# Where ScalarE's silus stand in a selective scan, and where the x projection ends

### What is the reference?

```python
xz = einsum('blc,dc->bld', layernorm(groupnorm(x)), in_proj_w)   # 384 -> 2 x 768
xb, z = split(xz, 2)
xc = silu(causal_depthwise_conv(xb, conv_w) + conv_b)            # 4 taps
x_dbl = einsum('bld,ed->ble', xc, x_proj_w)                      # dt (24), B (16), C (16)
dt = softplus(dt_part @ dt_w.T + dt_b)
def step(h, inp):                                                # 4096 tokens, 16 states a channel
    dA  = exp(dt_t[:, :, None] * A[None])
    dBx = (dt_t * x_t)[:, :, None] * B_t[:, None, :]
    h = dA * h + dBx
    return h, einsum('bdn,bn->bd', h, C_t)
out = (y + xc * D) * silu(z) @ out_proj_w.T
```

### Which lines change?

Three blocks of silus a chunk stood at n = 0 of tiles 3, 4 and 5, each a silu of two tiles of xc and one of two tiles of z. They become four blocks at n = 11 of tiles 2 to 5, between the decays of states 14 and 15: xc and z of the first pair; xc of the second; xc of the third and z of the second; z of the third. The first 16 parts of the input projection end at g = 74 in place of 77; the three thirds of the x projection go from g = 78, 79, 83 to 75, 76, 77 and the copy to xd from 84 to 78; the last two parts (z) follow at 79 and 83 to 84, where the first waits for xd, since it writes the PSUM bank that xd is copied from. The stores of xc and z to DRAM are split accordingly, the store of B and C is issued ahead of the load of the next x, and ScalarE's second product with C goes from n = 12 to 11. Some slots of the next normalisation and of the scaling move by one to three states, and the dt projection in tile 5 from n = 5 to 4.

```diff
-TURN_STATE_AT, TIMES_CT_AT = (8, 10, 13), (8, 12, 14)
+TURN_STATE_AT, TIMES_CT_AT = (8, 10, 13), (8, 11, 14)
...
-VAR_AT, RSTD_AT, NORM_AT, LN_AFFINE_AT = 10, 11, (13, 15, 17), (14, 16, 18)
+VAR_AT, RSTD_AT, NORM_AT, LN_AFFINE_AT = 10, 11, (14, 15, 17), (15, 16, 18)
...
-IN_SLOTS = [g for g in range(22, 78) if g % NS >= QUIET]
-SILU_AT = (48, 64, 80)
-X_AT, COPY_X_AT, TURN_C_AT, COPY_CT_AT, SCALE_AT = (78, 79, 83), 84, 86, 91, (86, 89, 94)
+IN_SLOTS = [g for g in range(22, 75) if g % NS >= QUIET]
+LAST_Z_STEPS, LAST_Z_COPIES = ((79, 79, 79), (83, 83, 84)), (80, 84)
+X_AT, COPY_X_AT, TURN_C_AT, COPY_CT_AT, SCALE_AT = (75, 76, 77), 78, 86, 91, (89, 93, 94)
...
-DT_AT = (4, 4, 4, 4, 4, 5)
+DT_AT = 4
...
 def step_at(k, j):
+    if k >= 16:
+        return LAST_Z_STEPS[k - 16][j]
     before = sum(steps_of(n) for n in range(k)) + j
-    return IN_SLOTS[len(IN_SLOTS) * before // sum(steps_of(n) for n in range(18))]
+    return IN_SLOTS[len(IN_SLOTS) * before // sum(steps_of(n) for n in range(16))]
...
+SILU_X, SILU_Z = (1, 3, 4), (2, 5, 6)
...
                     if 2 <= d < 5 and q < NCH:
-                        store_silu(q, d - 2)
+                        store_x(q, d - 2)
+                        if d != 3:
+                            store_z(q, d // 2 - 1)
...
                         load_xj(q, 0)
+                        store_bc(q)
                         if q + 1 < NCH:
                             load_x(q + 1, q + 1)
-                        store_bc(q)
...
+                            if k == 2:
+                                store_z(q, 2)
...
+            def silus(q, d):
+
+                if d == 2:
+                    silu_x(q, 0)
+                    silu_z(q, 0)
+                elif d == 3:
+                    silu_x(q, 1)
+                elif d == 4:
+                    silu_x(q, 2)
+                    silu_z(q, 1)
+                else:
+                    silu_z(q, 2)
                 act.preload_act_table_set(EXP_LN)
...
                         if n == SUM_AFTER:
+                            if q < NCH and d >= 2:
+                                silus(q, d)
                             refill(m, SUM_AFTER + 1 + RD)
...
-                        if g in SILU_AT:
-                            silu(q, SILU_AT.index(g))
...
                     else:
                         pe.wait_ge(s_iev, q * 18 + k - 1)
+                    if k == 16:
+                        pe.wait_ge(s_xd, q + 1)
...
             def project_x(q, third):
 
                 if third == 0:
-                    pe.wait_ge(s_iev, q * 18 + 17 if q else ND)
-                pe.wait_ge(s_si, q * 6 + 2 * third + 1 if q else third + 1)
+                    pe.wait_ge(s_iev, q * 18 + 15 if q else ND)
+                pe.wait_ge(s_si, q * 6 + SILU_X[third] if q else third + 1)
```

More of the change, by code:

```diff
@@ L115, in step_at @@
 def step_at(k, j):
+    if k >= 16:
+        return LAST_Z_STEPS[k - 16][j]
     before = sum(steps_of(n) for n in range(k)) + j
-    return IN_SLOTS[len(IN_SLOTS) * before // sum(steps_of(n) for n in range(18))]
+    return IN_SLOTS[len(IN_SLOTS) * before // sum(steps_of(n) for n in range(16))]
 def copy_at(k):
+    if k >= 16:
+        return LAST_Z_COPIES[k - 16]
     return step_at(k, steps_of(k) - 1)
+SILU_X, SILU_Z = (1, 3, 4), (2, 5, 6)
 AFFINE_STEPS = 1 + 1 + 3 + 1 + 2
@@ L463, in store_x1, with store_x, store_z @@
                     sp.dma_start(x1_d[(i - 1) % NAT][(i - 1) // NAT], back).then_inc(s_os, 16)
-            def store_silu(q, k):
-                sp.wait_ge(s_si, q * 6 + 2 * k + 2)
+            def store_x(q, k):
+                sp.wait_ge(s_si, q * 6 + SILU_X[k])
                 sp.dma_start(xc_d[q, :, 2 * k:2 * k + 2, :], xc[:, 2 * k:2 * k + 2, :]).then_inc(s_xcs[k], 16)
+            def store_z(q, k):
+                sp.wait_ge(s_si, q * 6 + SILU_Z[k])
                 sp.dma_start(z_d[q, :, 2 * k:2 * k + 2, :], zt[:]).then_inc(s_zs[k], 16)
@@ L676, in copy_in, with silu_x, silu_z @@
                     nc.scalar.activation(zt[:, t % 2, :], src[:], ACT.Copy).then_inc(s_iev, 1)
-            def silu(q, k):
+            def silu_x(q, k):
                 act.wait_ge(s_iev, q * 18 + 6 * k + 4)
                 nc.scalar.activation(xc[:, 2 * k:2 * k + 2, :], xc[:, 2 * k:2 * k + 2, :], ACT.Silu).then_inc(s_si, 1)
+            def silu_z(q, k):
                 act.wait_ge(s_iev, q * 18 + 6 * k + 6)
                 nc.scalar.activation(zt[:], zt[:], ACT.Silu).then_inc(s_si, 1)
+            def silus(q, d):
[9 more added lines that the diff above has]
+                    silu_z(q, 2)
                 act.preload_act_table_set(EXP_LN)
@@ L1365, in turn_c @@
                 pe.wait_ge(s_xd, q + 1)
+                if q:
+                    pe.wait_ge(s_iev, q * 18 + 17)
                 for b in range(NT):
@@ L1416, in body @@
                         g = d * NS + n
-                        if n == DT_AT[d] and (d < ND - 1 or q < NCH):
+                        if n == DT_AT and (d < ND - 1 or q < NCH):
                             project_dt(*((i, d + 1) if d < ND - 1 else (q, 0)))
```

### Where does the old version spend its time?

How to read it: one execution, slowest core, us unless ns; L and a number is a source line. 1 busy time by engine, 2 the same in 40 slices (tenths; PEclk the granted TensorE clock), 3 DMA queues, 4 the chain that set the end, 5 groups by cost and what they waited for, 6 DMA issues and landing times. The chain is left out here.

```text
span 1726.9 us, 23759 instructions; the slowest of 8 cores (1710.9 to 1726.9 us)
## 1 busy us (share of the span) xinstructions
PE 1453.8 (84%) x7276; PEld 913.7 (53%) x7276; DVE 1480.1 (86%) x1757; ACT 1240.0 (72%) x3011; POOL 1349.4 (78%) x745
## 2 busy tenths in 40 slices
PE   1879997999889987998799879987998776659996
PEld 0336664565555545554455455555554555437763
DVE  5469888988899999998999899998999999974664
ACT  1477878679778986898689878987798777643421
POOL 0089897898889998999899989998899999950100
PEclk9877888788789999999899999998999887789998
DMA  7270118102440234113511351126111631110111
GB/s 236 75 213 25 37 38 250 45 13 74 129 147 32 73 111 160 37 54 96 188 44 38 90 210 43 37 87 213 43 38 69 213 107 36 50 55 19 36 36 42
DMA packets 40750, 152.89 MB, mean 89 GB/s; under 512 B 6613, under 2 KB 6837, under 8 KB 34222
## 3 DMA queue, kind: packets, MB, share of 16 engines
q1 hardware_dynamic: 40046, 148.22, 26.2%
q0 software_dynamic: 576, 3.15, 0.5%
HBM read 113.85 MB, written 35.13 MB: 86 GB/s over the span
## 5 line engine op out<-in xcount | busy, mean ns | idle before, releaser
L1158 POOL TENSOR_TENSOR dbx<-u,bb 128x1024 f32<-128x1024 f32 x384 | 904.4, 2367 | 15.6 <-issue 9.3
L753 ACT ACTIVATE p_da<-dt,neg_a 128x512 f32<-128x512 f32 x768 | 526.4, 688 | 16.2 <-DVE dt L989 6.7
L1015 DVE TENSOR_TENSOR_SCAN h<-p_da,state_h,dbx 128x512 f32<-128x512 f32 x384 | 484.6, 1268 | 51.7 <-ACT p_da L753 39.8
L1001 DVE TENSOR_TENSOR_SCAN p_da<-p_da,state_v,dbx 128x512 f32<-128x512 f32 x384 | 481.7, 1273 | 4.7 <-ACT p_da L753 2.9
L1169 POOL TENSOR_TENSOR hc_g<-h,cc 128x512 f32<-128x512 f32 x240 | 306.3, 1276 | 61.7 <-DVE h L1015 60.4
L1342 PE MATMUL p_yt<-ident,hc_v 128*128 128x128 f32 x1536 | 248.1, 294 | 30.5 <-DVE hc_v L1025 30.2
L1342 PEld LDWEIGHTS p_yt<-ident,hc_v 128*128 128x128 f32 x1536 | 198.0, 152 | 136.5 <-issue 95.3
L1254 PE MATMUL p_g<-xs,win 128*128 128x512 f32 x504 | 253.2, 628 | 3.3 <-ACT xc L672 3.3
L1025 DVE TENSOR_TENSOR hc_v<-cc,p_da 128x512 f32<-128x512 f32 x384 | 251.8, 666 | 4.8 <-PE p_yt L1342 4.8
L783 ACT ACTIVATE state_v<-p_da 128x1 f32<-128x1 f32 x384 | 65.4, 170 | 162.0 <-DVE hc_v L1025 161.5
L1250 PE MATMUL p_g<-xb,cdiag 128*128 128x512 f32 x336 | 173.8, 628 | 0.0
(11 more groups left out here) (180 smaller groups left out, 1946.3 us busy)
## 6 DMA issues: line engine op xcount, KB each, us to landing
bb<-bc_spill SPq DMA_DIRECT2D x32, 1024.0 KB, 16.5
cc<-bc_spill SPq DMA_DIRECT2D x16, 1024.0 KB, 12.1
xc_spill<-xc SPq DMA_DIRECT2D x24, 512.0 KB, 2.6
xj<-xc_spill SPq DMA_DIRECT2D x48, 256.0 KB, 4.3
zj<-z_spill SPq DMA_DIRECT2D x48, 256.0 KB, 4.1
z_spill<-zt SPq DMA_DIRECT2D x22, 512.0 KB, 4.0
cc<-bc_spill SPq DMA_DIRECT2D x8, 768.0 KB, 19.9
xc<-in_x SPq DMA_DIRECT2D x8, 768.0 KB, 12.3
```

The source lines that it names most:

```text
L753: nc.scalar.activation(p_da[ring_at(m, n) % RD][:], dt[:, d % 2, :], ACT.Exp, scale=neg_a[:, d, n:n + 1])\
L1001: nc.vector.tensor_tensor_scan(psum, psum, dbx[:, e % RB, :], state_v[:, d, k:k + 1], ALU.mult, ALU.add).then_inc(s_scan, 1)
L1015: nc.vector.tensor_tensor_scan(h[:, h_slot(m, n), :], psum, dbx[:, e % RB, :], state_h[:, d, k:k + 1], ALU.mult, ALU.add).then_inc(s_scan, 1)
L1158: nc.gpsimd.tensor_tensor(dbx[:, (m * NS + n) % RB:(m * NS + n) % RB + PB, :], both, bb[:, n:n + PB, :], ALU.mult)\
```

### What were the times without the change?

| | |
|---|---|
| time, median of 3 runs | 1715.89 us (1714.54 to 1716.33) |
| the profiled execution | 1728.69 us; span of the slowest core 1726.9 us |
| spans of the 8 cores | 1710.9 to 1726.9 us |
| busy share of the span | VectorE 86%, TensorE 84%, GpSimd 78%, ScalarE 72% |
| one silu block | table load 1.283, silu of xc 1.057, silu of z 1.040, table load 1.283 us, x21 |
| x projection, one third (two tiles) | 1.93 us on TensorE |
| ScalarE's copy to xd | 0.667 us, x8 |

### Faster or slower?

Run time went up by 1.9%.

The changed kernel is slower: the ratio to the kernel before is 1.0191 (95% interval 1.0123 to 1.0259), about 33 us on 1716. Its undisturbed runs took 1753.32 and 1755.82 us; the median of all six, 1793.38 us, holds runs in which one die was granted a lower clock, and the ratio leaves those out.

What follows compares the result with a forecast made beforehand. It took GpSimd to bound the kernel where the change acts. Gains of 15 and 3 us, less 9 for the z step ahead of the additions and 2 for state 15's late decay, gave 7 us gained: 1709 us (1693 to 1723).

Steps and rivals of the forecast that it cites:

- the strongest way to the other side: End of tile 4: z step's wait for xd holds additions, products, gate and turn over 4 us; 1723 us; slower overall 0.24.
- the bad case: Tile 5 loses more than it gains through the held additions, 1 us a chunk: 1723 us.
- the term of 1 to 1.5 us a chunk: Tiles 4 to 5: z step ahead of the last additions delays y's copy and state 5's scan; 9 us lost.
- The late decay of state 15: VectorE's scans: the late decay of state 15 was to cost 2 us in all.
- GpSimd as the limit: Tile with ScalarE's second silu block: GpSimd busy 29.64 of 29.80 us; removing VectorE's decay waits in tiles 2 to 4 worth about nothing.
- The gains foreseen: Tile 5: GpSimd's waits end with xd ready earlier, 15 us; tile 0: B and C reloaded earlier, 3 us.
- the 15 us: Tile 5: xd ready ahead ends GpSimd's waits for softplus exponential and dt, at most 2.2 us a chunk, 15 in 7.
- The 3 us for the gate in tile 0: Tile 0: reloading B and C earlier may remove VectorE's unattributed waits ahead of the gate, 7.1 us over 4; 3 counted.

### Why was the prediction wrong?

It forecast 1709 us (1693 to 1723), a little faster; the kernel became slower by a ratio of 1.0191.

**The main cause.** The change puts a step of the input projection (a z step, at n = 15 of tile 4) on TensorE in front of the additions of the products of states 13 to 15, and that step must wait for xd, the output of the x projection, because it writes the PSUM bank that xd is copied from. In one chunk of the trace TensorE waited 4.39 us there (28.5 us in seven chunks), worked 5.17 us, and only then added; VectorE waited 4.12 us for a product buffer and ScalarE 6.32 us to copy y. With nothing but the two last z steps moved behind those additions the kernel took 1717.33 us, a ratio of 1.0006 (0.9969 to 1.0044): all of the net loss is there.

**The step that failed.** What the prediction mis-sized is how far the held additions delay the work of tile 5. It saw that this z step holds back the additions, and named it as the strongest way to the other side. It estimated that ScalarE's copy of y comes about 4 us later, that the scan of state 5 in tile 5 then ends only 1 to 2 us later, and that this takes back 1 to 1.5 us a chunk (9 us); even the bad case was 1 us of net loss a chunk (1723 us). The traces give both delays, counted from VectorE's last addition of the softplus in tile 4. Before (core 3):

```profile
954.91 0.69 DVE L989 TENSOR_TENSOR dt<-dt,p_da 128x512 f32<-128x512 f32 x1
965.07 0.60 ACT L730 ACTIVATE yt_s<-p_yt 128x512 f32<-128x512 f32 x1 [0.92 <-PE p_yt L1342]
971.90 1.28 DVE L1015 TENSOR_TENSOR_SCAN h<-p_da,state_h,dbx 128x512 f32<-128x512 f32 x1 [2.10 <-ACT p_da L753]
```

Changed (core 4; the last row is the scans of states 4 and 5):

```profile
1147.35 0.69 DVE L1020 TENSOR_TENSOR dt<-dt,p_da 128x512 f32<-128x512 f32 x1
1165.88 0.60 ACT L761 ACTIVATE yt_s<-p_yt 128x512 f32<-128x512 f32 x1 [6.32 <-PE p_yt L1375]
1169.14 2.45 DVE L1046 TENSOR_TENSOR_SCAN h<-p_da,state_h,dbx 128x512 f32<-128x512 f32 x2
```

The copy of y starts 18.5 us after that addition in place of 10.2: 8.4 us later and not 4. The scan of state 5 ends 24.2 us after it in place of 18.3: 6.0 us later and not 1 to 2, for VectorE itself stood still, 4.12 us for the product buffer and 1.43 us for the gate's input. From the changed kernel to the one with the z steps behind the additions, a chunk falls from 180.6 to 173.9 us. So the term of 1 to 1.5 us a chunk measured 6.7, or 47 us over seven in place of 9; in the ratio of the slowest cores about 32 us of it show (1.0191 less 1.0006, of 1716). Two things made the delay long:

- When xd is ready. The copy to xd stands on ScalarE behind the wait for state 14's product, and that product behind the scan of state 15, whose decay the silus delay; VectorE waited 2.19 us there. So the new place of the silus lengthened the very wait that the z step had in front of it. With the copy to xd one state earlier, TensorE's wait fell from 28.5 to 15.4 us, VectorE's for the buffer from 29.1 to 6.7 us, the stretch from tile 4 to tile 5 from 34.7 to 31.6 us, and the shortest span that any core had in any run from 1726.8 to 1699.6 us; the times of the slowest core were too scattered (1746.46 and 1767.1 us) to show it.
- What the z step takes. Behind the additions its six matmuls took 2.74 us; after the wait they took 5.17 in that chunk, and 4.41 to 5.46 in all seven. The windows of the changed kernel (stretch, length, TensorE busy, its weight loads, VectorE, ScalarE, GpSimd, granted clock, DMA share, GB/s) show why:

```profile
1154.50:1158.90 4.40, 0.03 (x1) 0.01 (x1) 4.39 (x5) 3.91 (x13) 3.58 (x3) 0.77 0.12 46
1158.90:1163.90 5.00, 4.98 (x6) 2.05 (x7) 1.62 (x2) 0.66 (x1) 5.00 (x3) 0.52 0.00 0
1163.90:1172.00 8.10, 8.10 (x52) 6.06 (x51) 5.93 (x7) 4.80 (x12) 4.15 (x4) 1.00 0.13 40
```

While TensorE idles the granted clock falls, through the z step it is 0.52 (1.2 of 2.4 GHz), and afterwards 1.00 again. The wait is paid a second time as half speed, on the same path. The Trainium skill, TensorE: Matmul & The Clock Gate, Part 1, says that the halved clock is the default state and that activity releases it; these three windows agree. What the slower step costs shows where xd was copied one state earlier: after the same wait of 2.21 us the step took 2.81 us in some chunks and about 4.5 in others, and the stretch from tile 4 was 29.95 or 31.64 us.

**The late decay of state 15: mis-sized.** It was given 2 us in all. The trace has 7.3 us of such waits a chunk (2.40, 0.83, 2.19 and 1.88 us in tiles 2 to 5). Most of it is an exchange: the waits for state 5's decay, 39.8 us in the kernel before, are gone but for 5.4 us at the very start. In the stretches from tiles 2 and 3 the two cancel: waits of 1.6 to 1.8 us each before, 2.4 and 0.8 after, and the stretches sum to 56.2 us after and 56.3 before. The wait in tile 5 is new there and is paid: with that silu block left out, and the z steps behind the additions, the stretch fell from 31.2 to 29.8 us. And moving the silu blocks alone into the kernel before, with the second product with C kept ahead of them, took 1746.78 us in a single run, and by the shortest span of a core 29 us more than before (1711.7 and 1683.0 us): their place was a loss that the rest of the change had to earn back.

**GpSimd as the limit: not borne out.** The prediction held that GpSimd bounds the kernel there, so that removing VectorE's waits for decays is worth about nothing. Cut at VectorE's last addition of the softplus in each tile, a chunk is six stretches. In one chunk (the fifth of seven; cores 3, 4 and 1) VectorE's work in them is 166.2 us before, 166.4 in the changed kernel and 166.1 with the z steps behind; its idle time is 8.2, 14.9 and 7.7 us, and none of it is a wait for GpSimd. The stretches differ by VectorE's idle time alone. With the silus behind the decay of state 15 the waits for that decay fell from 58.5 to 13.2 us and the kernel did not gain (1.0256, 1.021 to 1.0302), but this does not make them free: other waits of VectorE came in their place, those for the gate's input first (17.0 to 31.7 us).

**The gains foreseen.** GpSimd's waits in tile 5 (1.56 and 0.62 us), which the prediction put down to the late xd, fell to 0.42 us and nothing, and with the z steps behind the additions both were gone and the stretch from tile 4 was 28.8 us against 30.5 before. But they also ended in the kernel before with only the silus and that product moved, where xd was copied as late as ever: GpSimd waited for neither, and that stretch was 28.2 us. So the 15 us were not the early x projection's to bring; they came with the silus' place, which cost more elsewhere. The 3 us for the gate in tile 0 are not shown: that gate lies in the stretch from tile 5, which became longer (29.3 to 32.0 us), and the unattributed waits in front of it do not occur on core 3 of the kernel before.

What stays open: how much the early projection and the other moved slots each gain. With the z steps behind, they and the loss by the silus' place cancel (1.0006), but the run of the silus alone kept other slots for the normalisation as well, so it does not part the two.

### What carries over to other kernels?

A step that waits for another engine, put into an in-order queue, holds back everything behind it: before moving one, list what follows it in that queue and who waits for that, and time the awaited result along the whole queue of the engine that makes it, not by its own duration. Here the cure was a change of place by three states, behind the work that others were waiting for, and it was worth a ratio of 1.0191 against 1.0006. When two moves of one change meet on a path (here silus that delay a decay, and a step that waits for a copy behind that decay's scan), price them together.

### What did the runs show of the hardware that was not expected?

TensorE's clock fell to its lower level over one wait of 4.39 us in the middle of a busy kernel: the six matmuls of 128x512 that followed took 5.17 us at a granted clock of 0.52, and 2.74 us in the kernel where the queue did not idle before them. After a wait of 2.21 us (the copy to xd one state earlier) the same six took 2.81 us in some chunks and about 4.5 us in others. A switch of ScalarE's tables showed nothing but the load: in the block of tile 4 of the changed kernel (load 1.28, silus 1.06 and 1.04, load 1.28 us), each load starts 0.02 us after the instruction before it has ended, and from the end of one decay to the start of the next 4.63 us pass (1148.44 + 0.71 to 1153.78) for two loads and two silus whose durations sum to 4.66. The Trainium skill, ScalarE: Activation LUTs, What ACT_TABLE_LOAD costs, has 1283 ns for a load and about 1380 ns of draining with every switch; the load agrees with this trace to the nanosecond (1283), the draining does not show in it, and the measurement decides.
